# Feed-forward rows accumulated onto the residual rows by scatters, and four smaller reorderings around them

## What was changed

Scatter: `add_rows` scatters the normalised `acc` tile onto `out` with `compute_op=ALU.add`; the residual gathers, their buffers, the sums on GpSimd and VectorE and their semaphores are gone, and `acc` is refilled once the scatters have landed. Hand-over: the joint slots of old and new tile are gone; the first four tiles of a pass are measured as soon as their additions are done, five row buffers (before: three) take the next pass's tiles, the transposes go to other banks and places, and the second four tiles are normalised behind the first gelu of the next pass. Router: the small count matmuls of attention's last tiles are issued within the output products, half a tile later. Loads: the key tile is requested ahead of the block, and a block (queries and values) is requested in four parts over several tiles. One evacuation of attention's last slots goes ahead of piece loads.

```diff
-    BLOCK_DMAS = 2
+    ROUTE_PLACE = 2
+
+    PARTS = ((0,), (1,), (2, 3), ())
+    BLOCK_DMAS = 2 * TILES
...
-            def load_block(bk):
-                b = bk % 2
+            def load_block(bk, parts):
...
-                sp.dma_start(qf[b][:], feats[blocks - 1 - bk, :, KV_HEADS:KV_HEADS + Q_TILES, :]).then_inc(block_in[b], 16)
-                sp.dma_start(vg[b][:], v_rows[blocks - 1 - bk]).then_inc(block_in[b], 16)
+                for part in parts:
+                    u, n = slice(part * pairs, (part + 1) * pairs), slice(part * groups, (part + 1) * groups)
+                    src = feats[blocks - 1 - bk, :, KV_HEADS + part * pairs:KV_HEADS + (part + 1) * pairs, :]
+                    sp.dma_start(qf[b][:, u, :], src).then_inc(block_in[b], 16)
+                    sp.dma_start(vg[b][:, n, :], v_rows[blocks - 1 - bk, :, n, :]).then_inc(block_in[b], 16)
...
-                    load_block(0)
+                    load_block(0, range(TILES))
             for t in range(tiles + 2):
                 if t == 0:
                     sp.wait_ge(mm_done, ALL)
                     sp.dma_start(bo[:], o_bias).then_inc(bo_in, 16)
+                if t + 2 < tiles:
+                    load_k(t + 2)
                 for g in tail_at(t):
                     slot(g)
                 if t == 0:
                     load_router()
-                    load_block(1)
-                if t + 2 < tiles:
-                    load_k(t + 2)
                 if t >= 2:
                     store_x1(t - 2)
-                if t % TILES == 0 and 0 < t < tiles - TILES:
-                    load_block(t // TILES + 1)
+                if t < tiles - TILES:
+                    load_block(t // TILES + 1, PARTS[t % TILES])
...
                     high_piece(i)
+                for e in units_at(ALL):
+                    drain(e)
                 for i in loads_at(ALL + 1):
                     load_piece(i)
-                for e in units_at(ALL):
-                    drain(e)
                 root(batch_at(ALL))
...
+            def route_beside(t, h):
+
+                r = 2 * (t - FIRST_ROUND)
+                if h == 0 and 0 < r <= Router.ROUNDS:
+                    sure_route.count(pe, r - 1, route_count)
+                if h == 1 and 0 <= r < Router.ROUNDS:
+                    sure_route.count(pe, r, route_count)
+                if h == 1 and t == TIES:
+                    sure_route.rank_of(pe, 0, sure_route.tie, route_rank, route_over)
+                if h == 0 and t == LISTING:
+                    sure_route.rank_of(pe, 1, sure_route.sel, route_rank, route_over)
+
...
                     pe.wait_ge(y_added, HALVES * (t - 1) + h + 1)
                 for k in range(KT):
+                    if k == ROUTE_PLACE:
+                        route_beside(t + 1, h)
                     rows = slice(k * HEADS, (k + 1) * HEADS)
                     a_hi = ctx_hi[t % 2][:, rows, :].rearrange("p h g -> p (h g)")
                     a_lo = ctx_lo[t % 2][:, rows, :].rearrange("p h g -> p (h g)")
@@ -1249,19 +1268,10 @@
                     scores_of(t)
                 if t == 1:
                     slot(ALL + 1)
-                r = 2 * (t - FIRST_ROUND)
                 output(t - 1, 0)
-                if 0 <= r < Router.ROUNDS:
-                    sure_route.count(pe, r, route_count)
-                if t == TIES:
-                    sure_route.rank_of(pe, 0, sure_route.tie, route_rank, route_over)
                 if t < tiles:
                     context_of(t)
                 output(t - 1, 1)
-                if 0 <= r < Router.ROUNDS:
-                    sure_route.count(pe, r + 1, route_count)
-                if t == TIES:
-                    sure_route.rank_of(pe, 1, sure_route.sel, route_rank, route_over)
                 if t == LISTING:
                     sure_route.list_part(pe, 0, route_list)
...
-    RING = 3
-    RES_RING = 2
+    RING = 5
+    LOOK = 2
...
+    TURNS_BESIDE = (0, 1, 3, 5)
...
-        turn_banks = [[t[:].rearrange("p (k n) -> p k n", n=P) for t in pair] for pair in (h_ps[1], o_ps[:2])]
+        turn_banks = [[t[:].rearrange("p (k n) -> p k n", n=P) for t in pair] for pair in (h_ps[1], o_ps[:2], h_ps[0])]
 
         def turn_of(x, u):
 
-            return u % 2 if x == 0 or u >= TILES else 0
+            return u % 2 if x == 0 or u >= TILES else 2 * (u % 2)
...
-            def gather_res(y, i):
-                b, used = res_use(y, i)
-                if used:
-                    pool.wait_ge(scattered[b], 16 * used)
-                gather(res[b][:], TT * y + i, res_in[b])
+            def add_rows(e, i):
+
+                pool.wait_ge(y_normed, e + 1)
+                pool.indirect_dma_start(out=out, out_offset=bass.IndirectOffsetOnAxis(ap=chosen[:, e:e + 1], axis=0),
+                                        in_=acc[:, i, :], in_offset=None, compute_op=ALU.add).then_inc(scattered, 16)
 
             def set_acc(tb):
                 pool.dma_start(acc[:, tb * TILES:(tb + 1) * TILES, :],
                                b2_rows.unsqueeze(1).to_broadcast([P, TILES, width])).then_inc(acc_set[tb], 16)
 
-            def slot(i, x, y):
-                if x and i + RING < TT:
-                    gather_x(TT * x + i + RING)
-                if y is not None:
-                    scale_y(TT * y + i)
-                if y is not None and i >= lag(y):
-                    finish(y, i - lag(y))
-
-            def lag(y):
-                return LAG if y + 1 < PASSES else 1
-
-            def finish(y, i):
-
-                e = TT * y + i
-                b, used = res_use(y, i)
-                if y + 1 < PASSES:
-                    pool.wait_ge(y_normed, e + 1)
-                    pool.wait_ge(res_in[b], 16 * (used + 1))
-                    nc.gpsimd.tensor_tensor(res[b][:], res[b][:], acc[:, i, :], ALU.add).then_inc(summed, 1)
-                    pool.wait_ge(summed, e + 1)
-                else:
-                    pool.wait_ge(last_summed, i + 1)
-                pool.indirect_dma_start(out=out, out_offset=bass.IndirectOffsetOnAxis(ap=chosen[:, e:e + 1], axis=0),
-                                        in_=res[b][:], in_offset=None).then_inc(scattered[b], 16)
-                if i and i + res_ring[y] - 1 < TT:
-                    gather_res(y, i + res_ring[y] - 1)
-                if y + 1 < PASSES and i % TILES == TILES - 1:
-                    set_acc(i // TILES)
-
-            for new in range(PASSES + 1):
-                if new < PASSES:
-                    for u in range(RING if new else TT):
-                        gather_x(TT * new + u)
-                if new:
-                    for u in range(res_ring[new - 1]):
-                        gather_res(new - 1, u)
-                slots(slot, new, range(TT))
-                if new == 0:
-                    for tb in range(TB):
-                        pool.wait_ge(turned, TILES * (tb + 1))
-                        set_acc(tb)
-                    pool.wait_ge(rest_listed, 1)
-                    for e in range(TT, PASSES * TT):
-                        gather(x_scale[:, e, :], e, scales_in, x1_scale, chosen_at)
-                if new:
-                    for i in range(TT - lag(new - 1), TT):
-                        finish(new - 1, i)
-            for b in range(RES_RING + RING):
-                used = sum(res_use(y, i)[0] == b for y in range(PASSES) for i in range(TT))
-                pool.wait_ge(scattered[b], 16 * used)
+            for u in range(TT):
+                gather_x(u)
+            for tb in range(TB):
+                pool.wait_ge(turned, TILES * (tb + 1))
+                set_acc(tb)
+            pool.wait_ge(rest_listed, 1)
+            for e in range(TT, PASSES * TT):
+                gather(x_scale[:, e, :], e, scales_in, x1_scale, chosen_at)
+            for u in range(RING):
+                gather_x(TT + u)
+            for i in FIRST:
+                scale_y(i)
+                if i:
+                    add_rows(i - 1, i - 1)
+            gather_x(TT + RING)
+            add_rows(TILES - 1, TILES - 1)
+            for u in range(RING + 1, TT):
+                gather_x(TT + u)
+            pool.wait_ge(scattered, 16 * TILES)
+            set_acc(0)
+            for i in SECOND:
+                scale_y(i)
+            for i in SECOND:
+                add_rows(i, i)
+            pool.wait_ge(scattered, 16 * TT)
+            set_acc(1)
+            for i in range(TT):
+                scale_y(TT + i)
+                if i:
+                    add_rows(TT + i - 1, i - 1)
+            add_rows(PASSES * TT - 1, TT - 1)
+            pool.wait_ge(scattered, 16 * PASSES * TT)
...
             def measure_y(y, i):
                 e = TT * y + i
-                dve.wait_ge(added, O_BANKS + OPS * (steps * (y + 1) - (TB - 1 - i // TILES)))
+                dve.wait_ge(added, O_BANKS + OPS * (steps * (y + 1) - (TB - i // TILES)) + HALVES * (i % TILES + 1))
                 if e:
```

(148 more changed lines are left out.)

## What the kernel has to compute

```python
x = x + _layernorm(attention(_layernorm(x)))

def ffn(x, w_r, b_r, w1, b1, w2, b2):
    scores = einsum('bld,d->bl', x, w_r) + b_r
    _, idx = top_k(scores, l // 2)                # 2048 of 4096 rows
    x_sel = take_along_axis(x, idx[:, :, None], axis=1)
    h = gelu(x_sel @ w1 + b1)                     # 1024 -> 4096
    out_sel = h @ w2 + b2                         # 4096 -> 1024
    return zeros_like(x).at[batch_ix, idx].set(out_sel)

x = x + _layernorm(ffn(_layernorm(x)))
```

## Where the time went without the edit

| | before |
|---|---|
| median of 3 runs | 2945.98 us |
| the profiled execution, its span | 2945.2 us, 2943.4 us |
| PE busy | 2791.4 us (95%) |
| DVE busy | 1704.1 us (58%) |
| ACT busy | 843.0 us (29%) |
| POOL busy | 480.5 us (16%) |
| DMA moved | 343.45 MB, 117 GB/s |
| mean granted TensorE clock | 0.978 |

### One profiled run, no edit

How to read it: one execution, slowest core, us unless ns; L and a number is a source line. 1 busy time by engine, 2 the same in 40 slices (tenths; PEclk the granted TensorE clock), 3 DMA queues, 4 the chain that set the end, 5 groups by cost and what they waited for, 6 DMA issues and landing times. The chain is left out here.

```text
span 2943.4 us, 41359 instructions
## 1 busy us (share of the span) xinstructions
PE 2791.4 (95%) x15924; PEld 2188.9 (74%) x15924; DVE 1704.1 (58%) x2510; ACT 843.0 (29%) x1114; POOL 480.5 (16%) x514
## 2 busy tenths in 40 slices
PE   7999999999998899999699999999978999999995
PEld 6777776666665678877578878888856888888884
DVE  6887776776777566679445543444444444434444
ACT  3333334333434323322322112122232122122121
POOL 1222221111211343333400010000043000000003
PEclk9999999999999899999799999999998999999997
DMA  6566534446455765763511121111135111111112
GB/s 220 183 231 214 206 123 136 144 148 196 141 184 168 202 177 152 199 167 80 175 54 50 44 81 55 43 50 50 43 109 191 43 50 50 43 56 43 50 36 79
DMA packets 201667, 343.45 MB, mean 117 GB/s; under 512 B 18288, under 2 KB 92656, under 8 KB 201520
## 3 DMA queue, kind: packets, MB, share of 16 engines
q1 hardware_dynamic: 186800, 298.42, 33.3%
q0 software_dynamic: 9536, 33.58, 3.2%
q10 hardware_dynamic: 5184, 9.44, 1.0%
HBM read 248.67 MB, written 92.70 MB: 116 GB/s over the span
## 5 line engine op out<-in xcount | busy, mean ns | idle before, releaser
L1582 DVE TENSOR_TENSOR f_acc<-f_o_ps,f_acc 128x512 f32<-128x512 f32 x512 | 345.8, 688 | 235.0 <-PE f_o_ps L1847 234.3
L1825 PE MATMUL f_h_ps<-f_xt_hi,f_w_hi 128*128 128x512 f32 x1024 | 403.6, 394 | 13.2 <-DVE f_xt_lo L1589 13.2
L1847 PE MATMUL f_o_ps<-f_w_hi,f_h_hi 128*128 128x512 f32 x1024 | 401.4, 392 | 10.4 <-DVE f_acc L1582 8.6
L1825 PE MATMUL f_h_ps<-f_xt_lo,f_w_hi 128*128 128x512 f32 x1024 | 400.6, 391 | 0.0
L1825 PE MATMUL f_h_ps<-f_xt_hi,f_w_lo 128*128 128x512 f32 x1024 | 400.4, 391 | 0.0
L1847 PE MATMUL f_o_ps<-f_w_lo,f_h_hi 128*128 128x512 f32 x1024 | 400.3, 391 | 0.0
L1847 PE MATMUL f_o_ps<-f_w_hi,f_h_lo 128*128 128x512 f32 x1024 | 400.2, 391 | 0.0
L1695 ACT ACTIVATE f_w_hi<-f_raw 128x1024 fp32r<-128x1024 f32 x128 | 135.2, 1056 | 883.7 <-DMA f_raw<-in_w 878.7
L814 DVE SCALAR_TENSOR_TENSOR p_stacked<-p_mm,p_bias,p_cs 64x512 f32<-64x512 f32 x384 | 287.9, 750 | 141.3 <-ACT p_squares L1009 86.6
L1570 DVE TENSOR_TENSOR f_w_lo<-f_raw,f_w_hi 128x1024 fp32r<-128x1024 f32 x128 | 156.3, 1221 | 334.3 <-ACT f_w_hi L1695 334.3
L719 POOL TENSOR_TENSOR p_stage<-p_stage,p_spread 128x512 f32<-128x512 f32 x128 | 170.2, 1334 | 510.2 <-DMA p_spread<-norm_scratch 485.8
(11 more groups left out here) (247 smaller groups left out, 4453.8 us busy)
## 6 DMA issues: line engine op xcount, KB each, us to landing
f_raw<-in_w SPq DMA_DIRECT2D x128, 512.0 KB, 3.6
p_spread<-norm_scratch SPq DMA_DIRECT2D x256, 128.0 KB, 3.9
feat_scratch<-p_stage SPq DMA_DIRECT2D x128, 256.0 KB, 2.8
p_xt<-in_x SPq DMA_DIRECT2D x32, 512.0 KB, 4.0
m_kraw<-feat_scratch SPq DMA_DIRECT2D x32, 512.0 KB, 7.8
m_qf<-feat_scratch SPq DMA_DIRECT2D x8, 2048.0 KB, 11.0
m_xr<-in_x SPq DMA_DIRECT2D x32, 512.0 KB, 7.3
out_x<-m_xr SPq DMA_DIRECT2D x32, 512.0 KB, 4.3
```

Of the source, the lines that this page charges most:

```text
L1582: nc.vector.tensor_tensor(acc[at], o_ps[j % O_BANKS][:], acc[at], ALU.add).then_inc(added, 1)
L1825: last = nc.tensor.matmul(h_ps[b][f][:], a, w, start=(k == 0 and t == 0), stop=(k == KT - 1 and t == 2))
L1847: last = nc.tensor.matmul(o_ps[j % O_BANKS][:], a, b, start=(f == 0 and t == 0), stop=(f == FT - 1 and t == 2))
```

## Measured

Run time went down by 1.5%.

The changed kernel takes 2901.95 us (median of four runs, 2898.72 to 2904.74) against 2947.28 us before (four runs): ratio 0.9848, 95% interval 0.983 to 0.9866, some 45 us faster.

What follows compares the result with a forecast made beforehand. The prediction took the matmuls to bound the kernel, with PE busy for 95% of the span. Its terms 8 + 5 + 20 + 12 = 45 us, off 2946, gave about 2901; it predicted 2902 us, range 2882 to 2930.

Steps and rivals of the forecast that it cites:

- block loads: Attention: PE waits 13.7 us for the key layout behind a whole block load, then works at half clock; about 8 us back.
- router sums: First router's rounds: PE waits 6.9 us for lane counts, which should be ready half a tile later; 5 us back.
- hand-over between the passes: 2150 to 2275: PE loses 29 us to a per-tile chain through sums and gathers; 20 us back.
- end: After PE stops at about 2910: without gathers and sums a tile costs GpSimd little beyond scale and issue; about 12 us back.
- a second loss just after the wait: Attention, just after the key layout wait: PE works only 4.54 of 10 us, at half clock; part of the 8 us.
- feared to slip: Router: VectorE, which waits for the sums, might slip instead, against the 5 us gain.
- some waiting stays: Hand-over: acc can be refilled only after the scatters have landed, so only 20 of 29 us come back.
- The price of the accumulating scatter: Scatters must read the row too; if one takes twice the plain one's 9.4 us, the sum shrinks by some 10 us.
- The feared case: Accumulating scatters take some 20 us a tile and serialise; acc's refills and the last tiles each 30 us later, about 2975.

## Looking back

### Why the prediction came out right, and which of its sizes were off

The main cause of the 45 us is that PE, the bounding engine at 95% busy, stands still less in three places: of the 42.1 us between the two profiles' spans, 36.3 are time in which it stood still (152.0 us before, 115.7 after). Alone on the kernel before, the changed loads and router sums of attention gave 13 us (ratio 0.9956) and the accumulating scatter, with the residual gathers and sums gone, 11 us (0.9963), together 24. By difference the remaining 21 us (17 in the profiles' spans) belong, with whatever the parts do to each other, to the new order at the hand-over and at the end: measuring a tile as soon as its additions are done, five row buffers, transposes ahead. In the stages where this order acts the profiles give it 6.2 us from the first to the last gelu, where the hand-over lies (13.3 us gained, 7.1 of them by the scatter alone), and 8.4 behind the last gelu (13.9, of them 5.5), 15 in all, so it is not clearly more than attention's 13. At the end the early measuring was shown by itself: with the last pass measured in the old order the stage from the last gelu to the end grew by 7.8 us. At the hand-over the order was not run without the scatter.

- **The forecast was 2902 us, by a sum of four terms: block loads 8, router sums 5, hand-over between the passes 20, end 12, together 45; 2901.95 was measured.** The total is partly luck: in the profiles the terms came to about 15 (for 8 + 5), 13 (for 20) and 14 (for 12), 42 in all, and one that was too large covered two that were too small.
- **Block loads, 8 us forecast: 4 to 5 measured by the first gelu.** PE's 13.7 us wait for the key layout did go, but with the load part alone the kernel gained 4 us (ratio 0.9987, interval up to 1.0001). Its context tiles ran 8.8 us ahead of the kernel before up to the 25th, and lost part of that in the last ones, where the router's waits remained. PE's wait for VectorE's masked scores took some of the 13.7 us back: 6.5 us before, 12.2 with the loads alone, 10.4 in the changed kernel. The prediction also counted a second loss just after the wait, 4.54 us of work in the 10 us from 960. That was the same wait: it ended at 965.46, and PE worked through all that was left of the 10 us; only the half clock there is a loss beside it.
- **Router sums, 5 us forecast: 8 to 9 measured beside the loads.** PE's wait for lane counts fell from 6.9 to 1.2 us and the last tiles of attention took 7.5 us less than before. VectorE, which was feared to slip while it waits for the sums, shows no wait for them in these tiles. What gave more than the 5.7 us of the wait was not tried.
- **Hand-over, 20 us forecast: 13 measured.** This is the step that failed. The prediction said that gathers and sums go, tiles run ahead and some waiting stays because `acc` is refilled only after the scatters. The waiting that stayed was another: no wait of PE names the refill. PE lost 15.3 us to a chain in order queues: a gather behind three accumulating scatters (8 us to land), ScalarE behind that gather, the fourth scatter behind ScalarE, the next gather behind it. With the three gathers merely requested ahead of the scatters, the same scatters and bytes took 2885.27 us (0.9796 of before, the changed kernel 0.9848), and that wait was 3.0 us. Another 6.6 us went to a weight load that ran beside four accumulating scatters.
- **End, 12 us forecast: 13.9 measured.** The reason given, a shorter row on GpSimd without gathers and sums, carries 5.5 us with the accumulating scatter; the earlier start, which the sum did not price, carries 7.8.
- **The price of the accumulating scatter.** The prediction had no row for it: it took the 9.4 us that the last plain scatter needed at most from its issue to the end of the span, and let the sum shrink by some 10 us if that doubled. This stretch grew to 11.8 us only, but from issue to landing the scatter did take twice as long: 6.5 us against 3.4, and 1.6 us of GpSimd to issue against 1.1. With plain scatters in its place, which leaves the residual out, the changed kernel took 2882.57 us (0.9788), so the price was some 18 us, in the profiles 12.9 from the first to the last gelu, where the hand-over lies, and 6.7 at the end. That it did not show in the total is the other part of the luck: gains that the sum had not priced, such as the early measuring, stand against it. The feared case, 20 us a tile and a loss overall, was far from it; the 2975 us named for it do not follow from its terms either, as 2901 and two delays of 30 us make 2961.

On the weight load: the Trainium skill, page "DMA: Bandwidth & Descriptors", section "Issuing engines are not separate DMA queues", says that transfers started by ScalarE, SyncE or GpSimd run on the same 16 DMA engines and interleave. The trace agrees: SyncE's weight loads land in 3.6 us in the median of the changed kernel, but the one requested at 2195.00, once the piece before it had been split, took 9.4 us beside GpSimd's scatters, at a DMA share of 1.01 from 2200 to 2205. ScalarE waited 11.04 us for it, and PE, behind VectorE, 6.6.

### What to carry to other kernels

When a scatter replaces gather, sum and scatter, price what is queued behind it as well as the work it saves: here the scatter saved 11 us alone, but in the changed kernel its slowness cost some 18 us, most of it through the gathers and weight loads behind and beside it. Request what the bounding engine waits for next ahead of the writes that are needed later; that order alone was worth 15 us more. Start a tile's closing work when its own additions are done, not when its whole step is.

### What the runs showed of the hardware

- Eight accumulating scatters of 512 KB held the software queue's engines for 25.3% of the stretch where plain ones held 9.9%, 2.6 times as long. Yet the profile counts 4.19 MB for both, and its HBM reads of the whole kernel are less than before by just the 8.39 MB of the gathers that went: the reading of the rows that are added to does not show in its bytes, so the GB/s of such a stretch understate it, and the DMA share is the column to read. The Trainium skill, page "DMA: Bandwidth & Descriptors", section "Rules for kernel authors", says that an accumulate reads its destination and writes it later; the longer hold agrees with that.
- In a row at the end, accumulating scatters were issued 3.1 us apart and kept the DMA share at 0.89 to 1.09 from 2870 to 2895: the span ends at 2901.3, 11.8 us after the last issue, against 9.4 us in the kernel before and 8.1 us with plain scatters in the changed kernel.
- The clock was granted at 0.50, its lower level of 1.2 GHz, from 2160 to 2170, after PE had stood still from 2155 us on, and at 0.62 in the mean of the 5 us in which it resumed (2170 to 2175). The eight transposes with which PE resumed took 1.97 us, the eight after them 1.03 us, so a hole costs more than its length.
